# Attention with weights folded across q, k, v and output, heads run in halves, and the maximum taken by pairs of 64-row matmuls

### What does this kernel compute?

```python
x = x + 0.5 * ffn(layernorm(x))
x = x + attn(layernorm(x))
x = x + 0.5 * ffn(layernorm(x))

# attn(z):
q = z @ wq @ fcq_w + fcq_b      # wq 128x64, fcq_w 64x1024
k = z @ wk @ fck_w + fck_b
v = z @ wv @ fcv_w + fcv_b
scores = einsum('bihd,bjhd->bhij', q, k) / sqrt(64)
out = einsum('bhij,bjhd->bihd', softmax(scores), v)
return out.reshape(b, n, 1024) @ fco_w + fco_b

# ffn(x): two experts of eight per token, weighted by a softmax of their logits
y = gelu(x @ w1 + b1) @ w2 + b2
```

### What does the change do?

The attention is rewritten in five respects.

- The weights of q and k are multiplied with each other once per head ahead of the loop (`g_h`, `g_l`), and those of v with those of the output (`fo_h`, `fo_l`). The keys and values of all heads are then the projections `u[1]` and `vv[b]` themselves, made once for each batch; only the query is made per head. The biases become one column per head (`qbias`) and a shift per row (`shift`).
- A head is two units of 512 queries. A unit has 8 steps of scores; `values` follows them by `LAG` steps.
- The pass for the maximum makes one tile of 128 queries by 1024 keys as two matmuls of 64 rows each, one on partitions 0 to 63 and one on 64 to 127 (`keys_up` holds the keys there), into the two banks of one of two double banks `duo`; VectorE reduces all 1024 columns in one instruction. Two tiles are made at each of the steps 1 and 5 of a unit.
- The maximum of a unit is turned, copied and moved into one row of `q2` by a DMA.
- The product with v accumulates in one bank per unit with 65 columns a block, in three matmuls in place of two; the copy to `acc_sb` and its addition are gone.

```diff
+        TILES_AT, QUERY_AT = (1, 5), 3
+        LAG, NORM_STEP = 5, 7
+        QHI_STEP, QLO_STEP = 3, 4
+        DVE_SPLITS = (2, 10, 13)
+        def extra(c, k):
+            return duo[(c + k) % 2]
...
+            def query(u_, h, c, i, b):        # TensorE
+                hq, half, bq = (h + 1, 1, b[2]) if c == 0 else (h + 2, 0, b[3])
+                dst = extra(c, 2)
+                if there(u_ + 1):
...
+                    pe.matmul(row, moved, ident16[:, :], start=True, stop=False)
+                    pe.matmul(row, tilemax[1 - c][:, :], minus_ident16[:, :], start=False, stop=False)
+                    pe.matmul(row, moved, minus_ident16[:, :], start=False, stop=True).then_inc(maxrows_done, 1)
+                if there(u_ + 3):
...
+                    pe.matmul(dst[:, 0:TGW], gh_, uu, start=True, stop=False)
+                    pe.matmul(dst[:, 0:TGW], gl_, uu, start=False, stop=True).then_inc(q_done, 1)
+            def tile_scores(u_, h, c, i, b, n):
+                k = n + n // 2
+                dst = extra(c, k)
...
+                for half in range(HALVES):
+                    r = slice(half * DK, (half + 1) * DK)
+                    kk = (u[1], keys_up)[half][r, b[2] * SEQ + half * TGW:b[2] * SEQ + (half + 1) * TGW]
+                    pe.matmul(dst[:, half * TGW:(half + 1) * TGW],
+                              q1[1 - i][r, (c * TPG + n) * P:(c * TPG + n + 1) * P], kk, start=True,
+                              stop=True).then_inc(smax_done, 1)
-                pe.matmul(dst[:, :], q1[i][:, ib * P:(ib + 1) * P], k1[i][:, half * TGW:(half + 1) * TGW],
-                          start=True, stop=True).then_inc(smax_done, 1)
...
-                pe.matmul(bank[3 + s % 2][:, :], k1[i][:, c], q1[i][:, t], start=True, stop=False)
-                pe.matmul(bank[3 + s % 2][:, :], k2[i][:, c], q2[i][:, t], start=False, stop=True).then_inc(st_done, 1)
+                pe.matmul(bank[2 + s % 2][:, :], u[1][:, k], q1[i][:, t], start=True, stop=False)
+                pe.matmul(bank[2 + s % 2][:, :], keys_h[:, k], q2[i][:, t], start=False, stop=True).then_inc(st_done, 1)
...
-                    pe.matmul(dst, hi[:, c], vv[i][:, j, 0:VW], start=(j == 0 and blk % 3 == 0), stop=False,
-                    last = pe.matmul(dst[:, 0:DK + 1], plow[s % RING][:, c], vv[i][:, j, 0:DK + 1], start=False,
+                    pe.matmul(dst, hi[:, r], vv[b][:, j, 0:AW], start=(j == 0 and t == 0), stop=False,
+                    pe.matmul(dst[:, 0:DK], hi[:, r], vv[b][:, j, AW:VW], start=False, stop=False,
+                    last = pe.matmul(dst, plow[s % RING][:, r], vv[b][:, j, 0:AW], start=False,
...
+            def head(h, i, b, last=False):
+                for s in range(STEPS):
+                    c, e = divmod(s, STEPS // HALVES)
+                    u_ = HALVES * h + c
+                    scores(h, i, b[1], s)
+                    if e in TILES_AT:
+                        for n in range(2):
+                            tile_scores(u_, h, c, i, b, 2 * TILES_AT.index(e) + n)
+                    if e == QUERY_AT:
+                        query(u_, h, c, i, b)
+                    if s >= LAG:
+                        values(h, b[1], s - LAG)
+                    elif there(u_ - 1):
+                        values(h - 1, b[0], s - LAG + STEPS)
...
+                act.activation(maxrows[1 - c][:, :], extra(c, 2)[0:TPG, TGW:TGW + P], ACT.Copy).then_inc(maxrows_ready, 1)
...
+                act.activation(q1[iq][:, half * TGW:(half + 1) * TGW], extra(c, 2)[:, 0:TGW], ACT.Identity,
+                               bias=hbias[iq][:, 0:1]).then_inc(q_hi, 1)
...
+                dve.scalar_tensor_tensor(out=q2[iq][0:DK, t], in0=extra(c, 2)[0:DK, 0:TGW], scalar=hbias[iq][0:DK, 0:1],
+                                         in1=q1[iq][0:DK, t], op0=ALU.add, op1=ALU.subtract).then_inc(q_lo, 1)
...
+                dve.wait_ge(smax_done, HALVES * (TPG * (u_ + 2) + n + 1))
+                dve.tensor_reduce(tilemax[c][:, n:n + 1], extra(c, n + n // 2), AX.X, ALU.max).then_inc(smax_red, 1)
...
+                sp.dma_start(q2[h % 2][DK:DK + 1, c * TGW:(c + 1) * TGW], maxrows[c][:, :]).then_inc(mrow_in, 16)
```

More of the change, by code:

```diff
@@ L89, in macaron_block @@
         falling = sb("falling", [P, E], F32)
[L90 to L94, removed]
+        vcol = sb("vcol", [P, PAIRS], F32)
+        qkcol = sb("qkcol", [P, 2, PAIRS, 2], F32)
+        qkprod = sb("qkprod", [P, H], F32)
+        qbias = sb("qbias", [P, H], F32)
+        hbias = [sb(f"hbias{i}", [P, 1], F32) for i in range(2)]
+        shift_h = sb("shift_h", [P, H], F16)
+        shift_l = sb("shift_l", [P, H], F16)
+        shift0 = sb("shift0", [P, H], F32)
+        shift = sb("shift", [P, BATCH, H, JB], F16)
         obias = sb("obias", [P, D], F32)
@@ L181, in macaron_block @@
         RING = len(prob)
-        acc_sb = sb("acc_sb", [P, JB, VW], F32)
         rsum = sb("rsum", [P, JB], F32)
[L184 to L187, removed]
+        tilemax = [sb(f"tilemax{i}", [P, TPG], F16) for i in range(2)]
+        maxrows = [sb(f"maxrows{i}", [TPG, P], F16) for i in range(2)]
         oh = [view(1024 * i, 512, F16) for i in range(2)]
@@ L343, in _ @@
                 sp.dma_start(brow32[r:r + E, F:F + D], b2).then_inc(rows_in, 16)
[L344 to L348, removed]
+            for w, b in enumerate((fcq_b, fck_b, fcv_b)):
+                sp.dma_start(brows[:, w, :], b.rearrange("(k p) -> k p", p=P)).then_inc(rows_in, 16)
             zero_sorted(1)
@@ L351, in _ @@
                 sp.dma_start(pw32[:, w, :], m).then_inc(attn_in, 16)
[L352 to L358, removed]
+            for w, m in enumerate((fcq_w, fck_w, fcv_w)):
+                sp.dma_start(fqkv_32[:, w, :], m).then_inc(attn_in, 16)
             sp.dma_start(obias[:, :], fco_b.rearrange("(a n) -> a n", a=1).partition_broadcast(P)).then_inc(obias_in, 16)
@@ L461, in gather @@
                             out=yback[part][:, t, r, :], out_offset=None, in_=sorted_out[i],
[L462 to L467, removed]
+                            in_offset=bass.IndirectOffsetOnAxis(ap=slot[:, i, r, t:t + 1], axis=0)).then_inc(y_back[part][t // 2], 16)
             pool.wait_ge(ident_ready, 1)
@@ L500, in _ @@
                                obias[:, :].unsqueeze(1).to_broadcast([P, NT, D]), ALU.add).then_inc(xbias_added, 1)
-            def add_acc(h):
-                pool.wait_ge(acc_out, h + 1)
-                pool.tensor_tensor(acc_sb[:, :, 0:DK], acc_sb[:, :, 0:DK], acc_sb[:, :, DK + 1:VW],
-                                   ALU.add).then_inc(acc_sum, 1)
-            def head(h, i, b, first=False, last=False):
+            for g in range(TG):
+                s = slice(g * TGW, (g + 1) * TGW)
+                pool.wait_ge(uh_ready, 2 * g + 2)
+                pool.tensor_copy(keys_h[0:DK, s], u[1][0:DK, s]).then_inc(keys_ready, 1)
+            pool.wait_ge(keys_ready, TG)
+            def head(h, i, b, last=False):
                 for s in range(STEPS):
-                    if s == ADD_STEP and not first:
-                        add_acc(h - 1)
                     if s not in dve_splits(last):
@@ L624, in _ @@
             gap_exp(1)
-            blocks(0, aside=tuple((ASIDE[c], lambda c=c: attn_high(c)) for c in range(4)))
+            blocks(0, aside=tuple((ASIDE[c], lambda c=c: attn_high(c)) for c in range(5)))
             def roots_one():
@@ L637, in _ @@
             blocks(1)
+            for n in range(4):
+                out_high(n)
             roots_one()
             highs_one()
-            ln_root(1, 2)
-            ln_high(1, 2)
-            ln_root(1, TG - 1)
+            for g in range(2, TG):
+                ln_root(1, g)
+                ln_high(1, g)
             def u_high(i):
-                g, w = divmod(i, 3)
+                g, w = divmod(i, 2)
                 act.wait_ge(u_done, i + 1)
+                if w == 1:
+                    act.activation(keys_up[DK:P, g * TGW:(g + 1) * TGW], u_bank(i)[DK:P, :], ACT.Copy)
@@ L682, in copy_acc, with v_high @@
-            def copy_acc(h):
-                act.wait_ge(pv_done, STEPS * (h + 1))
-                wait(act, head_ready, h)
-                for b, (lo, hi) in enumerate(((0, 3), (3, 6), (6, 8))):
-                    last = act.activation(acc_sb[:, lo:hi, :],
-                                          bank[b][:, 0:(hi - lo) * VW].rearrange("p (n c) -> p n c", c=VW),
-                                          ACT.Copy)
-                last.then_inc(acc_out, 1)
-            def head(h, i, b, first=False, last=False):
+            def v_high(b):
+                act.wait_ge(v_done, b + 1)
+                act.activation(vv[b][:, :, 0:DK], bank[4 + b].rearrange("p (j d) -> p j d", d=DK), ACT.Copy).then_inc(v_hi, 1)
@@ new lines, in _, with query_high @@
+            for b in range(BATCH):
+                for i in range(4):
+                    u_high(4 * b + i)
+                v_high(b)
+            def query_high(u_, h, c, i, b):
```

(237 more changed lines are left out.)

453 lines of the change are left out of this document (183 added, 270 removed).

### What does the profiler show before the change?

How to read it: one execution, slowest core, us unless ns; L and a number is a source line. 1 busy time by engine, 2 the same in 40 slices (tenths; PEclk the granted TensorE clock), 3 DMA queues, 4 the chain that set the end, 5 groups by cost and what they waited for, 6 DMA issues and landing times.

```text
span 1022.4 us, 28246 instructions
## 1 busy us (share of the span) xinstructions
PE 845.6 (83%) x9985; PEld 589.7 (58%) x9985; DVE 828.7 (81%) x1523; ACT 641.9 (63%) x1232; POOL 634.7 (62%) x626
## 2 busy tenths in 40 slices
PE   1199963799999999999999999999999988269970
PEld 1188951256556556555655555555565687269970
DVE  6756585699999999999999999999999866625562
ACT  2276742677777777777777677678777753147640
POOL 4840625378778778777877767777786822470614
PEclk9999986899999999999999999999999998569995
DMA  9843211000000000000000000000000000043222
GB/s 255 217 125 88 74 46 26 0 2 2 2 0 1 0 0 0 0 0 1 1 2 1 0 0 0 0 0 0 0 0 1 2 2 2 29 120 102 72 71 56
DMA packets 50771, 33.15 MB, mean 32 GB/s; under 512 B 5096, under 2 KB 48256, under 8 KB 50704
## 3 DMA queue, kind: packets, MB, share of 16 engines
q1 hardware_dynamic: 46608, 23.83, 8.7%
q0 software_dynamic: 4096, 8.40, 2.9%
HBM read 17.79 MB, written 14.42 MB: 32 GB/s over the span
## 4 chain that ended last, share of the span: by engine, by line
PE 62%; DVE 14%; issue 7%; POOL 7%; ACT 6%; DMA 2%; ACTq 0%; POOLq 0%; DVEq 0%; SPq 0%
PE bank L990 8%; PE bank L991 8%; PE bank L1005 8%; PE duo L974 7%; PE bank L1007 4%; PE bank L974 3%; POOL sorted_in L447 3%; PE bank L741 3%; PE bank L743 3%; PE bank L742 3%; ACT work L670 3%; POOL heads L460 3%; PE bank L834 2%; DVE work L1384 2%; DVE work L1365 2%
## 5 line engine op out<-in xcount | busy, mean ns | idle before, releaser
L515 POOL TENSOR_TENSOR work<-work 128x512 f16<-128x512 f32 x221 | 239.2, 1095 | 127.4 <-ACT work L698 127.4
L1374 DVE TENSOR_REDUCE tilemax<-duo 128x1 f32<-128x512 f32 x320 | 206.3, 673 | 10.6 <-PE duo L974 10.6
L698 ACT ACTIVATE work<-bank 128x512 f32<-128x512 f32 x256 | 152.1, 594 | 97.7 <-PE bank L991 96.1
L990 PE MATMUL bank<-work 128*128 128x512 f16 x512 | 194.7, 380 | 15.8 <-DVE work L1384 14.7
L991 PE MATMUL bank<-work 128*128 128x512 f16 x512 | 194.0, 379 | 0.0
L460 POOL DMA_INDIRECT heads<-sorted_out,slot x64 | 65.3, 1021 | 124.5 <-DMA sorted_out<-work 106.3
L1374 DVE TENSOR_REDUCE tilemax<-bank 128x1 f32<-128x512 f32 x192 | 129.5, 674 | 1.6 <-PE bank L974 0.6
L974 PE MATMUL duo<-work 128*128 128x512 f16 x320 | 122.2, 382 | 1.7 <-DVE work L1361 1.7
L515 POOL TENSOR_TENSOR plow<-xl 128x512 f16<-128x512 f32 x95 | 107.1, 1142 | 19.0 <-ACT xl L698 19.0
L1005 PE MATMUL bank<-work 128*128 128x129 f16 x1024 | 114.4, 220 | 0.4 <-ACT acc_sb L687 0.4
L1262 DVE TENSOR_TENSOR work<-work 128x512 f16<-128x512 f32 x92 | 63.3, 691 | 60.6 <-ACT work L593 59.2
(11 more groups left out here) (229 smaller groups left out, 2438.3 us busy)
## 6 DMA issues: line engine op xcount, KB each, us to landing
heads<-sorted_in SPq DMA_DIRECT2D x44, 128.0 KB, 3.0
sorted_out<-work SPq DMA_DIRECT2D x44, 128.0 KB, 1.8
heads<-ffn_w SPq DMA_DIRECT2D x8, 512.0 KB, 7.3
sorted_in<-work SPq DMA_DIRECT2D x24, 128.0 KB, 2.1
x<-attn_z SPq DMA_DIRECT2D x4, 256.0 KB, 4.3
sorted_in<-heads,slot POOLq DMA_INDIRECT x64, 2.2
heads<-sorted_out,slot POOLq DMA_INDIRECT x64, 2.5
y<-x SPq DMA_DIRECT2D x4, 256.0 KB, 2.4
```

Source lines behind the costliest of these rows:

```text
L515: pool.tensor_tensor(plow[s % RING], prob[s % RING], hi, ALU.subtract).then_inc(plow_pool, 1)
L698: act.activation(prob[s % RING], bank[3 + s % 2][:, :], ACT.Exp, scale=SCALE).then_inc(exp_done, 1)
L990: pe.matmul(bank[3 + s % 2][:, :], k1[i][:, c], q1[i][:, t], start=True, stop=False)
L1374: dve.tensor_reduce(tilemax[i][:, n:n + 1], extra(f)[:, :], AX.X, ALU.max).then_inc(smax_red, 1)
```

### What were the times without the change?

| what | value |
|---|---|
| median of 3 runs | 1021.64 us |
| lowest, highest | 1021.17 us, 1023.57 us |
| the profiled execution: its own time, its span | 1024.12 us, 1022.4 us |
| busy TensorE, VectorE | 845.6 us, 828.7 us |
| busy ScalarE, GpSimd | 641.9 us, 634.7 us |
| instructions | 28246 |

### What did the forecast say?

The prediction took TensorE and VectorE, level in the attention loop, as the bound: 15.5 us plus about 1 us of waits, 16.5 us a head, 528 us for all. 1021.6 - 92 + 8 gave about 938 us, range 908 to 980.

### Did it help?

Run time went down by 6.9%.

| what | before | after |
|---|---|---|
| median | 1021.4 us | 950.9 us |
| profiled execution: its own time, its span | 1024.12 us, 1022.4 us | 951.85 us, 950.1 us |
| ratio after to before | | 0.9306, 95% interval 0.9285 to 0.9326 |
| busy TensorE, VectorE | 845.6, 828.7 us | 802.4, 682.6 us |
| busy ScalarE, GpSimd | 641.9, 634.7 us | 535.1, 609.1 us |

The account below looks back on a forecast made before the run.

Parts of the forecast that it names:

- The product with v: Attention loop, TensorE: 5.6 us of values a head, the same columns in more pieces; one `values` call occupies 0.35 us.
- Ahead of the loop: Before the attention loop: folded weights, key copies and a first head after all four norm groups may cost about 8 us.
- That the attention loop decides: Attention stage: 32 heads of about 19.4 us, about 620 us of the span, forecast to fall to 528 us.
- both engines get shorter: Attention loop, per head: TensorE to 15.5 us; VectorE from 18.5 us busy to 15.2 us.
- they stay level: Attention loop: TensorE at 15.5 us and VectorE at 15.2 us a head remain level, double banks and a DMA between them.
- the pairs overlap: Maximum pass on TensorE: 16 half-height matmuls a head cost like 8 if pairs overlap; without overlap a head takes 17.2 us.
- The terms of a TensorE head: Attention loop: 36 matmuls, 16 half-height ones costing like 8, 5.6 us of values, about 0.4 us of rows: 15.5 us.
- The row of the maximum: Attention loop, TensorE: the rows were counted at about 0.4 us a head.
- The 1 us of waits: Attention loop: about 1 us a head allowed for waits, with two double banks and the maximum row's DMA between the engines.
- The way to slower: Attention loop: pairs run serially, four reduction waits of about 1.3 us: 22.4 us a head, about 1118 us; slower 0.04.

### Why was the prediction right, and which terms were off?

The main cause: the attention loop fell from 624.2 to 541.5 us because a head's TensorE work became shorter and VectorE's work fell well below it, so that TensorE now runs without waits. By matmul starts a head had about 18.4 us of TensorE work and took 19.5 us (624.2 us over 32 heads); now about 16.9 us of work take 16.92 us. By this estimate some 48 us of the loop's 82.7 us are shorter work and some 35 us are waits that went. Ahead of the loop 11.7 us were given back. Together with 1.3 us behind the loop that is the 72.3 us between the two spans. The prediction said 938 us in 908 to 980; 950.9 us were measured. It had the loop fall by 92 us, and it fell by 82.7 us.

**That the attention loop decides, and that its length is close to TensorE's matmul work: right.** With the query's two matmuls done twice the loop took 26.3 us more, where 61 x 0.43 us, the added work inside the loop, is 26.2 us: nothing hides a matmul any more. Halving VectorE's reduction changed nothing (538.7 us from first to last scores against 538.5 us).

**That both engines get shorter: right; that they stay level: wrong.** The prediction had VectorE fall from 18.5 us a head to at most 15.2 us, level with TensorE's 15.5 us; it fell to 14.0 us (82.8% of 16.92 us) and now has time to spare. The wide reduction takes 1221 ns where two of 512 columns took 2 x 673 ns, and the three subtractions a head by which VectorE makes low parts of the exponentials take 682, 682 and 1081 ns where they took 1355, 1193 and 1019 ns. With six reductions a head added on VectorE, about 4.0 us, the loop grew by 34.4 us and TensorE waited again; the kernel took 985.93 us where the kernel before took 1020.54 us on the same chip. TensorE's shorter work alone would therefore have brought about half of the 70 us, or less, as that run did not give VectorE all of its old load back. The other half of the test, a shorter VectorE with TensorE's old work, was not run as such. The nearest is the kernel with both matmuls of a pair on the same 64 rows: by estimate its TensorE work is 18.6 us a head (16.9 + 1.7), a little over the 18.4 us of before, and its first to last scores took 593.4 us against 619.9 us before.

**That the pairs overlap: right; what they cost: undersized.** They start at most 10 ns apart, and with both on the same 64 rows the loop took 54.9 us more. But the prediction priced them like half as many plain matmuls, 1.72 us a head. Going in and out of 64-row matmuls adds about 0.1 us on either side of a visit, four visits a head: 2.54 us a head, 0.8 us more. With plain 128-row matmuls for the maximum, as many and without gaps, the loop was 26.6 us longer, so the pairs brought about half of what the overlap alone is worth.

**The terms of a TensorE head: 15.5 us predicted, 16.92 us measured.** The pairs are 0.8 us of the difference. The row of the maximum is 0.3 us: its matmuls, with 4 columns of weights, show the same gaps, 0.355 us a unit where 0.2 us was counted. The product with v is 0.3 us: four groups of three matmuls of 64 and 65 columns, 0.03 us apart, take about 0.37 us a call (0.36 to 0.38 in the timeline), where 0.35 us was read for four groups of two of 129 and 65 columns; there are 16 calls a head. Together that is the whole 1.4 us.

**The 1 us of waits: wrong, but about the right size.** The prediction reached 16.5 us by adding 1 us for the double banks and the DMA of the row. There are none: halving the reduction brought nothing, the matmul work counted above fills the 16.92 us, and TensorE lacks a record for 1.3 us of 541.5 us. That 16.5 us came near is luck: the allowance stood in for the 1.4 us of matmul work that was not counted, which left the loop 13.5 us longer than forecast (541.5 against 528 us).

**Ahead of the loop: 8 us allowed, 11.7 us measured.** The first feed-forward layer ends 8 us later (153 against 145 us): its stretch holds TensorE work that stood nowhere before, the products of the folded weights, and TensorE is busy for 97.5 of 99 us there. Part of it is clock, which the prediction did not count: from 97.5 to 104.3 us the granted clock was 0.50 (the 1.2 GHz level), falling while 32 matmuls of two columns filled TensorE's record (94.6 to 98.9 us); the kernel before kept 1.00 from 54 to 145 us. From 99.2 to 104.3 us matmuls of 128 columns started 0.107 us apart in place of 0.055, so by estimate 2.5 us of the 8 were lost to it. Whether those narrow matmuls are the reason was not tested. The remaining 3.7 us lie between gather and first scores, where all four norm groups now come first; no run took these apart.

**The way to slower**, about 1118 us, needed pairs one after the other and a wait for VectorE at each visit. The first alone, built in a run, cost 55 us; the second did not occur. Its sum leaves out the 8 us ahead of the loop that the forecast itself counts.

### What carries over to other kernels?

Two engines that are both 96% busy in a loop have to be cut together: with VectorE loaded again, about half of the gain was gone here. Half-height matmuls in pairs do overlap, but each passage between full and half height cost about 0.1 us here: a visit of two pairs saved 0.43 us and gave 0.2 us back. By estimate a visit of one pair would save next to nothing and a longer one more; neither was run. Where the busy share is near full, take the pace from the starts, count each kind of passage as work, and test it by adding a known amount of work to one engine.

### What was not expected of the hardware?

- Passing between 128-row and 64-row matmuls took about 0.1 us each way, about 25 us over 128 visits; two runs that differ only in the height of the same number of matmuls lay 27.3 us apart.
- Three 128-column matmuls with weights of only 4 columns show such gaps too: 0.30 us from the start of the 512-column matmul ahead to the first of them, and 0.16 us from the last of them to the next, where they follow each other at 0.05 to 0.06 us. That it is the same cause was not tested. The timeline after the change:

```profile
401.15 0.38 PE L1053 MATMUL bank<-work,keys_h 128*128 128x512 f16 x1
401.45 0.22 PE L1011 MATMUL duo<-ident,shift 128*4 128x128 f16 x1
401.51 0.22 PE L1012 MATMUL duo<-minus_ident,tilemax 128*4 128x128 f16 x1
401.56 0.22 PE L1013 MATMUL duo<-minus_ident,shift 128*4 128x128 f16 x1
401.72 0.39 PE L1018 MATMUL duo<-uq,g_h 128*128 128x512 f16 x1
```
